# Flamingo block on one core: TensorE transposes issued one by one behind the products of other tiles

**Trace summary.** The page is one execution under the profiler, slowest core; times in us unless marked ns, Lnnn a source line. Parts: engine busy times, 40 slices in busy tenths (PEclk is TensorE's granted clock), DMA queues, the critical chain, the costliest instruction groups (busy, mean ns, idle before and its releaser), DMA issues.

```text
span 121.7 us, 1899 instructions
## 1 busy us (share of the span) xinstructions
PE 117.5 (97%) x568; PEld 95.4 (78%) x568; DVE 94.9 (78%) x190; ACT 85.8 (71%) x183; POOL 96.5 (79%) x111
## 2 busy tenths in 40 slices
PE   7999999999999999999999999999999999999980
PEld 6478888888887988878889888878888888888870
DVE  0178989987996995699957992998859948988991
ACT  3454899999999979267998794469997972245200
POOL 2249999929079989999985999994748999999970
PEclk9999999999999999999999999999999999999999
DMA  3999699743562320027761302557000013220045
GB/s 104 338 337 342 195 404 370 257 143 107 137 187 108 96 76 5 3 104 270 270 218 32 140 5 86 169 176 240 18 0 5 5 57 115 86 86 0 0 153 192
DMA packets 10109, 17.15 MB, mean 141 GB/s; under 512 B 1522, under 2 KB 2036, under 8 KB 10100
## 3 DMA queue, kind: packets, MB, share of 16 engines
q1 hardware_dynamic: 9808, 16.78, 40.4%
q10 hardware_dynamic: 292, 0.26, 0.7%
HBM read 12.59 MB, written 4.19 MB: 138 GB/s over the span
## 4 chain that ended last, share of the span: by engine, by line
PE 96%; DVE 2%; issue 0%
PE ps_y L446 37%; PE ps_ffn L459 23%; PE ps_score L381 7%; PE ps_turn L413 6%; PE ps_score L413 3%; PE ps_score L536 3%; PE ps_y L413 3%; PE ps_ffn L348 2%; PE ps_turn L333 2%; PE ps_y L404 2%; PE ps_ffn L404 2%; PE ps_score L390 1%; PE ps_turn L381 1%; PE ps_y L528 1%; PE ps_ffn L475 1%; PE ps_ffn L357 1%
## 5 line engine op out<-in xcount | busy, mean ns | idle before, releaser
L951 POOL TENSOR_TENSOR xt_lo<-xt_raw,xt_hi 128x512 fp32r<-128x512 f32 x16 | 22.0, 1380 | 5.6 <-ACT xt_hi L587 3.2
L446 PE MATMUL ps_y<-pt_hi,xt_hi 128*128 128x512 f32 x64 | 18.0, 402 | 0.0
L446 PE MATMUL ps_y<-pt_hi,xt_lo 128*128 128x512 f32 x64 | 17.5, 395 | 0.0
L446 PE MATMUL ps_y<-pt_lo,xt_hi 128*128 128x512 f32 x64 | 17.5, 395 | 0.0
L459 PE MATMUL ps_ffn<-w_sign,zt_hi 128*128 128x512 f32 x60 | 17.2, 408 | 0.0
L459 PE MATMUL ps_ffn<-w_sign,zt_lo 128*128 128x512 f32 x60 | 16.5, 396 | 0.0
L575 ACT ACTIVATE prob<-ps_score,neg_max 128x512 f32<-128x512 f32 x14 | 9.5, 681 | 9.9 <-DVE neg_max L723 9.9
L446 PEld LDWEIGHTS ps_y<-pt_hi,xt_lo 128*128 128x128 f32 x64 | 12.0, 188 | 2.9
L446 PEld LDWEIGHTS ps_y<-pt_lo,xt_hi 128*128 128x128 f32 x64 | 12.0, 188 | 2.9
L790 DVE SCALAR_TENSOR_TENSOR ffn<-ps_ffn,rstd,gain 128x512 f32<-128x512 f32 x14 | 10.4, 745 | 4.6 <-PE ps_ffn L459 3.1
L446 PEld LDWEIGHTS ps_y<-pt_hi,xt_hi 128*128 128x128 f32 x64 | 11.7, 188 | 2.4
(11 more groups left out here) (192 smaller groups left out, 273.3 us busy)
## 6 DMA issues: line engine op xcount, KB each, us to landing
xt_raw<-in_x_t_dram SPq DMA_DIRECT2D x16, 256.0 KB, 2.9
ctx_sb<-in_ctx_t_dram SPq DMA_DIRECT2D x8, 256.0 KB, 5.1
x_sb<-in_x_dram SPq DMA_DIRECT2D x8, 256.0 KB, 4.6
ctx_sb<-in_x_dram SPq DMA_DIRECT2D x8, 256.0 KB, 5.7
out_dram<-x SPq DMA_DIRECT2D x8, 256.0 KB, 2.0
out_dram<-ctx_sb SPq DMA_DIRECT2D x7, 256.0 KB, 2.0
w_raw<-in_weight_t_dram SPq DMA_DIRECT2D x4, 256.0 KB, 6.9
ln_w<-in_ln_weight_dram SPq DMA_DIRECT2D x1, 256.0 KB, 5.8
```

The costliest lines, as they stand in the source:

```text
L446: mm = pe.matmul(ps_y[t % 2][:, :], lhs[:, t, k, :], rhs[:, k, :], start=(k == 0 and i == 0), stop=(k == KN - 1 and i == 2))
L951: nc.gpsimd.tensor_tensor(xt_lo[:, t, :, :], xt_raw[:, t, :, :], xt_hi[:, t, :, :].bitcast(f32), ALU.subtract).then_inc(xt_lo_done, 1)
```

**Starting point.**

| what | value |
|---|---|
| measured time, median of 3 | 122.8 us (122.55 to 123.7) |
| profiled execution, span | 121.7 us |
| PE (matmul) busy | 117.5 us, 97%, x568 |
| PEld (weight load) busy | 95.4 us, 78% |
| DVE / ACT / POOL busy | 94.9 / 85.8 / 96.5 us |
| chain that ended last | PE 96%, DVE 2% |
| of it L446 `ps_y` / L459 `ps_ffn` | 37% / 23% |
| of it transposes L413 (`ps_turn`, `ps_score`, `ps_y`) | 6% + 3% + 3% |
| granted TensorE clock | 9 tenths or more in all 40 slices |

**Reference program.**

```python
def xattn(teacher_logits, teacher_features, Wq, bq, Wk, bk):
    query = einsum('bnc,dc->bnd', teacher_features, Wq) + bq
    key = einsum('bnc,dc->bnd', teacher_features, Wk) + bk
    energy = einsum('bnd,bmd->bnm', query, key)
    attention = softmax(energy, axis=-1)
    return einsum('bln,bmn->blm', teacher_logits, attention)

def ffn(x, weight, gamma, beta, ln_weight, ln_bias):
    xn = (x - mean) * rsqrt(var + EPS) * ln_weight + ln_bias     # over the last axis
    out = einsum('bsk,ok->bso', xn, sign(weight))
    return out * max(abs(weight)) * gamma + beta

x = x + tanh(g_xattn) * xattn(layernorm(x), ctx_1024, Wq, bq, Wk, bk)   # x [4,512,512], ctx [4,512,256]
x = x + tanh(g_ffn) * ffn(layernorm(x), weight, gamma, beta, ln_weight, ln_bias)
```

**Modification.** The transposes of a tile are no longer issued four in a row by `turn` at a place of their own. They are issued singly, one behind each product of a tile that was already near: the ffn tiles 0 behind products of `attend(b, 2)`, 1 behind the scores of tiles 2 and 3, 2 behind `feed(b, 1)`, 3 behind `attend(b+1, 0)`; the probability tiles 0 and 1 behind `attend(b, 3)`, tile 2 behind `feed(b, 1)`. Each tile has 4 blocks, so 28 transposes for each of the first three batches and 8 in the last, 92 in all, are moved. Which banks they write, and what the other engines do and in what order, is as before. The probability tiles 3, the first batch's, and two ffn tiles of the last batch stay in rows of four.

```diff
@@ scores(b, t)
-                mm.then_inc(score_ready, 1)
+                    if i == 2:
+                        mm.then_inc(score_ready, 1)
+                    beside_scores(b, t, i)
@@
+            def turn_block(bank, src, ready, k):
+                mm = pe.transpose(bank[:, k * P:(k + 1) * P], src[:, k * P:(k + 1) * P], ident[:, :])
+                if k == KN - 1:
+                    mm.then_inc(ready, 1)
+            def ffn_block(b, t, k):
+                if k == 0:
+                    pe.wait_ge(zw_done, T * b + t + 1)
+                turn_block(ps_turn[t % 2], zw[:, t, :], zt_ready, k)
+            def prob_block(b, t, k):
+                if k == 0:
+                    pe.wait_ge(prob_done, T * b + t + 1)
+                    if t < 2:
+                        pe.wait_ge(exp_done, T * b + t + 3)
+                    else:
+                        pe.wait_ge(x1_done, T * (b - 1) + t + 1)
+                turn_block(prob_bank(b, t), prob[:, t, :], pt_ready, k)
+            def beside_attend(b, t, n):
+                if t == 2 and n < KN:
+                    ffn_block(b, 0, n)
+                if t == 3 and b == B - 1:
+                    if n >= 2 * KN:
+                        ffn_block(b, 1, n - 2 * KN)
+                elif t == 3:
+                    if n >= KN:
+                        prob_block(b + 1, n // KN - 1, n % KN)
+                if t == 0 and b > 0 and n < KN:
+                    ffn_block(b - 1, 3, n)
+            def beside_feed(b, t, n):
+                if b < B - 1 and t == 1:
+                    if n < KN:
+                        ffn_block(b, 2, n)
+                    else:
+                        prob_block(b + 1, 2, n - KN)
+            def beside_scores(b, t, n):
+                if b > 0 and t >= 2 and 3 * (t - 2) + n < KN:
+                    ffn_block(b - 1, 1, 3 * (t - 2) + n)
@@ attend(b, t), inside the loops over i and k
+                        beside_attend(b, t, i * KN + k)
@@ feed(b, t), inside the loops over i and k
+                        beside_feed(b, t, i * KN + k)
@@ back(b)
                 scores(b + 1, 1)
-                turn_ffn(b, 0)
                 attend(b, 2)
-                turn_ffn(b, 1)
                 if is_first(b):
                     spread_max()
                 scores(b + 1, 2)
                 scores(b + 1, 3)
                 feed(b, 0)
                 attend(b, 3)
-                turn_ffn(b, 2)
-                turn_prob(b + 1, 0)
-                turn_prob(b + 1, 1)
-                turn_prob(b + 1, 2)
                 feed(b, 1)
                 turn_prob(b + 1, 3)
                 feed(b, 2)
-                turn_ffn(b, 3)
```

More of the change, by code:

```diff
@@ L447, in attend @@
                                        start=(k == 0 and i == 0), stop=(k == KN - 1 and i == 2))
-                mm.then_inc(y_ready, 1)
+                        if i == 2 and k == KN - 1:
+                            mm.then_inc(y_ready, 1)
+                        beside_attend(b, t, i * KN + k)
             def feed(b, t):
@@ L460, in feed @@
                                        start=(k == 0 and i == 0), stop=(k == KN - 1 and i == 1))
-                mm.then_inc(ffn_ready, 1)
+                        if i == 1 and k == KN - 1:
+                            mm.then_inc(ffn_ready, 1)
+                        beside_feed(b, t, i * KN + k)
             def spread_max():
```

**Effect.** The kernel now needs 2.8% more time.

The changed kernel took 126.35 us (median of 4 runs, 126.16 to 126.81) against 122.8 us before (median of 4 runs, 122.55 to 123.7): a ratio of 1.0278, 95% interval 1.0236 to 1.032, so it is slower by 3.4 us (0.0278 x 122.8). Its profiled execution spans 124.5 us against 121.7.

What follows compares the result with a forecast made beforehand. TensorE was taken as the bound, busy 97% of the span. 122.8 + 1.35 (waits ahead of feed(b, 2)) + 0.3 (turned probabilities) gave about 124.4 us; the prediction was 124.2 us, range 121.6 to 125.8.

Steps and rivals of the forecast that it cites:

- No gain and no price in single issue: TensorE, between two products: one transpose alone costs 0.11 us as in a row; 92 moved, 0 us, give or take 0.5.
- the way to a faster kernel: TensorE: a lone transpose's weight load and drain vanish beside a product, 92 x 0.055 = 5 us less; chance of faster 0.17.
- The wait ahead of ffn product tile 2: TensorE before feed(b, 2): its bank is emptied near 68.7 to 68.8, needed at 68.42; about 0.45 us in three batches, 1.35.
- The wait ahead of the next batch's attention: Split of the turned probabilities is as late; 0.3 us allowed, an estimate, in the batch with no scores to bridge it.
- a wait that the prediction put at nothing: TensorE ahead of the first moved probability transpose: the prediction named no wait there and gave it no term.
- the split behind it: Split of the turned probabilities, behind late ffn tile 2: as late as that tile, with 0.3 us allowed in one batch.

**Why the prediction was right in its direction and wrong in its size.**

The prediction was 124.2 us with a range of 121.6 to 125.8; the changed kernel took 126.35 us, a ratio of 1.0278 (1.0236 to 1.032). The direction, "slower", was its likeliest one.

**The main cause.** TensorE, which had no waits between its first attention product and its last product, now stands idle there for about 3.2 us in seven places, and that stretch grew by 3.30 us. The change moved transposes past the room that the engines that serve them had. The largest part, 1.74 us: the four transposes of ffn tile 2 are complete halfway through the ffn product tile 1 instead of ahead of it. ScalarE rounds them, VectorE takes the rest, and only then does VectorE empty the PSUM bank that ffn product tile 2 needs. With this tile alone moved, 12 transposes on the kernel before, TensorE stood 1.03 us in each of three batches and the kernel took 126.3 us, a ratio of 1.0257. That is as much as nearly the whole loss, because the same late tile costs more when the others are not moved with it. With all 92 transposes left single and only VectorE's two instructions exchanged, so that the bank is emptied first, that wait went to zero and the ratio fell to 1.0137.

**No gain and no price in single issue: right.** The prediction read from rows of four and of sixteen that entry and exit are free, so that a single transpose costs 0.11 us as before. The changed kernel's pairs take 0.344 us, a product (0.235) plus a transpose in a row (0.109). Thirty-two single transposes where nothing was due took the time of before (0.9984, 0.9951 to 1.0016), and rows of four issued as late as the single ones kept most of the loss (1.0239): TensorE's stretch was 3.12 us longer with them and 3.30 us with the 92 single ones. The trace shows the trade: the transpose's weight load hides under the product, the next product's load starts only with the transpose. By this the way to a faster kernel (119.4 us, with half of each transpose hidden) falls too.
The Trainium skill says in "TensorE: Matmul & The Clock Gate", section "Step-by-step: what each phase is for", that weight loads are pulled ahead of running matmuls; the trace agrees for the transpose's load, 0.21 us ahead of its transpose. The Trainium skill gives in "TensorE: Matmul & The Clock Gate", section "LDWEIGHTS (loading the stationary operand)", a load time of columns / 1.2 ns, from which 0.107 us is an estimate for 128 columns. In the trace one load of a transpose has a record of 0.14 us, longer than that, but the four of a row take 0.47 us together, so they start (0.47 - 0.14) / 3 = 0.11 us apart, which agrees with it. No run here tells a limit by these loads from one by the transpose's own columns.

**The wait ahead of ffn product tile 2: right, sized too small.** Predicted 0.45 us in three batches, 1.35 in all; measured 0.58, 1.74 in all. The chain came as forecast (rounding 1.58 us behind the effective start of the ffn product, 1.54 forecast; bank empty 0.35 us after it was needed, 0.3 to 0.4 forecast). The difference is about 0.1 at its end, where TensorE's first product came 0.23 us after VectorE's instruction ended and the forecast had about 0.1 for it.

**The wait ahead of the next batch's attention: foreseen, sized too small.** An allowance of 0.3 us stood for it; it measured 0.54 us, behind the third rest of the turned probabilities. The prediction counted only that VectorE's rests come later. The change also took away the row of ffn tile 3, 0.44 us, that had stood between ffn product tile 2 and this attention tile, so the rests were needed that much sooner. Where that row stayed and only ffn tile 2, or only probability tiles 0 and 1, were moved, TensorE waited 0.11 and 0.12 us here. Where the row was gone and nothing else was late, it waited 0.06 us. The rest is VectorE's fixed chain of work: when the bank was emptied first and TensorE arrived sooner, this wait grew to 0.86 us.

**The step that failed: a wait that the prediction put at nothing.** It followed one deadline, that of ffn tile 2, and the split behind it, and gave the moved probability transposes no deadline of their own. Each of the three batches now waits 0.30 us for the bank of the first of them, 0.9 us in all, the largest part of what its sum left out. That transpose was moved ahead by seven products of the last attention tile and a row of four, 2.1 us (7 x 0.235 + 0.44). At the same time ffn tile 1, now transposed among the scores, held ScalarE back by 0.69 us (exponential of score tile 2 at 62.54 instead of 61.42, in a stream 0.43 us later). Together that is 2.8 us, and the room before was 2.6 (the bank was free at 62.18 and needed at 64.80); about 0.17 more goes from the end of ScalarE's read (63.30) to the transpose (63.47). With ffn tile 1 in its old place and the probability transposes moved, this wait did not occur.
A second deadline was missed too, though it cost nothing in the changed kernel. Eight transposes inside the last attention tile make its result 0.87 us later for VectorE, which must add it before it empties the bank for ffn product tile 2. Alone this cost a ratio of 1.0084 (1.0047 to 1.0121), 0.25 us ahead of each ffn product tile 2. In the changed kernel it hid behind the later ffn tile 2, and it appeared when that tile was put back: the ratio fell only to 1.0207, where the theory of a single late tile had expected 124.1 us, 1.011.
So 3 x 0.58 + 3 x 0.30 + 0.54 = 3.2 us replaces the predicted 1.65: 0.9 more for the wait that was left out, 0.4 and 0.2 more for the two that were sized too small. The range ended at 125.8 us, 0.5 us too low.

**What to carry to other kernels.**

On an engine that is busy 97% of the time, an instruction moved to a better looking place changes nothing in the engine's own sum unless its price there is lower, so price it first from rows at hand: one, four and sixteen in a row. Then list every consumer of what is moved and everything that now comes later or sooner relative to it (what it was moved into, and what waits behind it in the other engines' fixed orders), and compare each with its slack; here three were overrun. They had about 0.6 us (third rest done at about 95.2, needed at 95.78), 0.73 us (bank empty at 67.69, needed at 68.42) and 2.6 us of room before the change, and the one with the most room was the one overlooked. Taking an instruction away from between two others moves a deadline as surely as adding one elsewhere. When a fix removes less than its wait, the next late input was standing behind the first, and waits must not be added up or taken off one by one without reading each trace anew.

**What the runs showed that was not expected.**

- The same late tile costs more alone than in company: 1.03 us ahead of ffn product tile 2 when only it was moved, 0.58 us when all were. The four transposes of probability tile 2, moved in between the late tile and the product that waits, fill 0.44 us of the difference of 0.45.
- A wait reads differently in different records: the idle times of the matrix engine ahead of ffn product tile 2 say 0.34 us, those of its weight loads 0.5 us, and the pitch of the starts 0.58 us. The pitch agrees with how much longer TensorE's stretch became (3.30 us, against 3.2 by the pitch).
- The bank under an exponential with an accumulator came free only after the separate read of that accumulator, 0.76 us behind its start (62.54 to 63.30), though the pass over the data is 0.67 us.
